# Seven small on-chip tiles are declared later, behind the large buffers of the second phase

## Chip, cores and metric

One core of one Trainium2 chip runs the whole kernel in one launch. The metric is the device time of that launch in microseconds (us). Before the change the median of three runs is 925.29 us (924.96 to 925.52).

## What is computed

The input is 16 samples of 512 rows by 256 float32 values. Each sample goes through a pre-norm linear-attention block with an MLP, a layer norm, a feed-forward block with ternary weights, and a last layer norm:

```
def layernorm(x): return (x - mean(x)) / sqrt(var(x) + 1e-5)      # over the 256 columns

def attn_block(x):                     # 16 heads of 16 columns
    q, k, v = split(affine_norm1(x) @ qkv_w + qkv_b)
    qf, kf  = elu(q) + 1, elu(k) + 1
    y = (qf @ (kf.T @ v)) / max(qf . sum(kf), 1e-6)
    x = x + y @ out_w + out_b
    return x + gelu(affine_norm2(x) @ w1 + b1) @ w2 + b2

x1  = layernorm(src + attn_block(src))
W1q, W2q = ternary(W1), ternary(W2)    # clip(round(W / (mean|W| + 1e-5)), -1, 1)
out = layernorm(x1 + relu(x1 @ W1q.T + b1f) @ W2q.T + b2f)
```

## The kernel before

The kernel works in two phases. In the first, an attention step runs for each of the 16 samples, and its result goes to DRAM (`x_dram`). In the second, an MLP step runs for each sample: the up product of the MLP of sample i+1 (`mlp_up`, L1161), the up product of the ternary block of sample i (`ffn_up`, L1195), the down product of the MLP (`mlp_down`, L1168) and the down product of the ternary block (`ffn_down`, L1226). Each of the five engines has its own instruction list, written by hand, with semaphores between them; nothing is planned by a scheduler, and the order on every engine and queue is the order in the text.

Precision comes from splitting a float32 value into a high and a low part in fp32r (`_h` and `_l` tiles). A product is then two or three matmuls for each chunk: `split_product` (L1039) issues high times high, high times low and low times high. Counted from the loops, each sample has 148 fp32r matmuls that stream 512 columns (36 in the attention step, 48 in `mlp_up`, 32 in `ffn_up`, 32 in `mlp_down`) and 120 that stream 256 columns (24 in `out_projection`, 32 in `mlp_down`, 64 in `ffn_down`). Over 16 samples that is 2368 and 1920. The small products of the attention state (L1082, L1107) and the transposes (L1035, L1245) are float32.

A matmul reads two operands from SBUF: the moving one is streamed through the array, the stationary one is loaded ahead of it (a weight load, engine PEld in the profile). In a row of the profile such as `pH<-x1T_h,w_h` the moving operand stands first, the stationary one behind it.

All SBUF tiles are taken from one stack (`sb`, L61): each lies behind the one declared before it, its size in a partition rounded up to 32 bytes. The tiles of `whole` come first (L68 to L96). The two phases each open a stack of their own on top of them (L100 and L145), so the tiles of phase 1 and phase 2 share the same bytes. The order of declaration is as follows.

- First come the weights (`wqkv`, `wout`, `w1s`, `w2_hl`, `fq1`, `fq2`), `cols`, `ident`, `b1c`, `row_b2`, `row_fb2` and `half4`. The program has `wqkv_h` at byte 16,512, `w1_h` at 32,896, `w2_hl` at 49,280, `fq1` at 65,664, `fq2` at 73,856 and `ident` at 82,176 of each partition. All of these are multiples of 64.
- Then come the seven tiles of the change, from byte 84,800 to 85,088: `last_bn` (96 bytes), `last_mv` (32), `last_veps` and `last_rstd` (16 each, taking 32), `x2_mv` (32), `x2_veps` and `x2_rstd` (16 each, taking 32). That is 288 bytes together.
- Then `minus1`, `warm` and the small tiles of the four layer norms (`bn`, `pair`, `dif`, `var`, `veps`, `nmean`, `rstd`, `nmr`, numbered 0 to 3 for LN_SRC, LN_X, LN_R and LN_Z), up to byte 86,432.
- Then phase 1 (`qkv_raw` at 86,432, `src_sb` at 152,224, `xT_h` at 172,704, `kf` at 189,088, `v_sb` at 193,184, `qf` at 201,440, `kvz` at 206,560, `x_sb` at 220,448 and others) and, over the same bytes, phase 2 (`x_in` at 86,432, `x1T_h` at 98,720, `hT_h` at 106,912, `uT_h` at 160,160, `x2T_h` at 205,216, `o_sb` at 213,408 and others). The large ones all start 32 bytes past a multiple of 64.

`kvz` has rows of 136 values, 544 bytes, so its two chunks start at 206,560 and 207,104, the first 32 bytes past a multiple of 64 and the second on one. `v_sb` has rows of 130 values, so its chunks start at eight different places between multiples of 64.

The seven tiles are used in the last sample alone. There the normalisations run tile by tile: `last_x2_moments` (L914) and `last_x2_normalise` (L924) use the `x2_` tiles on VectorE (DVE in the profile), and `last_output` (L993) and `last_normalise` (L1007) the `last_` tiles. GpSimd (POOL) computes the power for both (L424 and L433). In all other samples `scale` (L250) does that for 128x4 values at a time.

Of the kernel before, what the change touches and what calls it, by code (L numbers as in the profile page):

```python
# [18 lines left out]
P = 128  # L19
# [4 lines left out]
T = N // P  # L24
# [30 lines left out]
def build(nc, src, qkv_w, out_w, w1, w2, fw1, fw2, cols_in, rows_in, const_in, out):  # L55
# [4 lines left out]
    with ExitStack() as whole:  # L60
        def sb(stack, name, shape, dt=F32):  # L61
            return stack.enter_context(nc.sbuf_tensor(name, shape, dt))
# [14 lines left out]
        row_b2 = sb(whole, "row_b2", [P, D])  # L77
        row_fb2 = sb(whole, "row_fb2", [P, D])
        half4 = sb(whole, "half4", [P, T])
        last_bn = sb(whole, "last_bn", [P, T, 6])  # L80
        last_mv = sb(whole, "last_mv", [P, T, 2])
        last_veps = sb(whole, "last_veps", [P, T])
        last_rstd = sb(whole, "last_rstd", [P, T])
        x2_mv = sb(whole, "x2_mv", [P, T, 2])
        x2_veps = sb(whole, "x2_veps", [P, T])
        x2_rstd = sb(whole, "x2_rstd", [P, T])
        minus1 = sb(whole, "minus1", [P, 1])
        warm = sb(whole, "warm", [P, 1])

# [55 lines left out]
        with ExitStack() as ph:  # L145

            x_in = sb(ph, "x_in", [P, T, D])
            r_sb = sb(ph, "r_sb", [P, T, D])
            x1 = sb(ph, "x1", [P, T, D])
            x1T = [sb(ph, f"x1T_{k}", [P, C, N], F32R) for k in "hl"]  # L150

            hT = [sb(ph, f"hT_{k}", [P, M, N], F32R) for k in "hl"]
            z_sb = sb(ph, "z_sb", [P, T, D])

            u_sb = sb(ph, "u_sb", [P, M, N])
            uT = [sb(ph, f"uT_{k}", [P, M, N], F32R) for k in "hl"]
            r2 = sb(ph, "r2", [P, T, D])
            x2 = sb(ph, "x2", [P, T, D])
            x2b = sb(ph, "x2b", [P, T, D])
            x2T = [sb(ph, f"x2T_{k}", [P, C, N], F32R) for k in "hl"]  # L160
            o_sb = sb(ph, "o_sb", [P, T, D])
            last_zs = x1
            last_os = x_in
            last_x2 = r_sb


        pT = whole.enter_context(nc.psum_tensor("pT", [P, C, N], F32))
# [1175 lines left out]
```

## Time and profile before

| | us |
|---|---|
| median of three runs | 925.29 |
| range of the runs | 924.96 to 925.52 |
| the profiled execution's own time | 925.21 |
| its span, first to last instruction | 923.2 |
| granted TensorE clock, mean | 0.999 of full |

The span is what the rows below divide. The profiled execution took 2.0 us more than its span, for what lies around it, and is 0.08 us under the median. PE stands for TensorE's matmuls, DVE for VectorE, ACT for ScalarE, POOL for GpSimd. Matmuls overlap in their pipeline, so how often one is started is read from differences of start times or from the chain that ended last, and not from the duration of one.

### The profile page before, as it was taken

How to read it: one execution, taken by the hardware profiler on the slowest of the kernel's cores; microseconds unless marked ns; L12 is line 12 of the kernel's file. 1: busy time of each engine (PE TensorE's matmuls, PEld its weight loads, DVE VectorE, ACT ScalarE, POOL GpSimd, SP SyncE). 2: the span in 40 equal slices, each digit the busy share in tenths (PEclk: the TensorE clock that was granted, in tenths of full speed). 3: DMA queues.
4: the chain of work that ended last, by engine and by line, in shares of the span. 5: the costliest groups of instructions: out<-in, count | busy, mean ns of one | idle time of the engine just before them, and what ended most of it. 6: DMA issues, size and time to landing. Idle time of an engine off the chain costs nothing.

```text
span 923.2 us, 16036 instructions
## 1 busy us (share of the span) xinstructions
PE 906.9 (98%) x5358; PEld 791.4 (86%) x5358; DVE 680.0 (74%) x1699; ACT 537.6 (58%) x961; POOL 262.9 (28%) x253
## 2 busy tenths in 40 slices
PE   6999999999999999999999999999999999999997
PEld 4888988989888888988888888888988889888886
DVE  6878877879897586776857668586775867768576
ACT  4666656565547456483664747557484564836633
POOL 3235221221330314234042331414224042340421
PEclk9999999999999999999999999999999999999999
DMA  8211121121111101101011010110101011010001
GB/s 285 70 73 65 47 83 54 58 79 46 71 67 47 47 23 47 47 23 68 23 45 45 23 68 23 45 40 28 45 34 57 23 45 45 23 68 23 23 23 47
DMA packets 16158, 48.38 MB, mean 52 GB/s; under 512 B 1664, under 2 KB 5120, under 8 KB 16128
## 3 DMA queue, kind: packets, MB, share of 16 engines
q1 hardware_dynamic: 15712, 47.20, 14.3%
q10 hardware_dynamic: 416, 0.80, 0.2%
q8 instruction: 17, 0.28, 0.1%
q14 instruction: 13, 0.11, 0.0%
HBM read 31.21 MB, written 16.78 MB: 52 GB/s over the span
## 4 chain that ended last, share of the span: by engine, by line
PE 95%; DVE 3%; DMA 1%; ACT 0%; issue 0%; POOLq 0%; POOL 0%; ACTq 0%; DVEq 0%
PE pH L1043 35%; PE pO L1184 13%; PE pO L1223 12%; PE pH L1203 12%; PE pO L1189 7%; PE pT L1035 6%; PE pO L1082 3%; PE pO L1043 3%; PE pT L1107 2%; PE pH L1107 2%; DMA qkv_raw<-qkv_w_dram 1%; DVE kf L675 1%; DVE uT_l L962 0%; DVE fq L780 0%; PE pO L1138 0%
## 5 line engine op out<-in xcount | busy, mean ns | idle before, releaser
L255 POOL TENSOR_TENSOR rstd<-veps,half 128x4 f32<-128x4 f32 x62 | 68.3, 1102 | 586.0 <-DVE veps L248 586.0
L881 DVE TENSOR_TENSOR hT_l<-pH,hT_h 128x512 fp32r<-128x512 f32 x128 | 88.4, 691 | 72.1 <-ACT hT_h L566 72.1
L1184 PE MATMUL pO<-w_hl,hT_h 128*128 128x512 f32 x512 | 136.2, 398 | 0.0
L561 ACT ACTIVATE pH<-pH,b1c 128x512 f32<-128x512 f32 x128 | 84.8, 662 | 64.1 <-PE pH L1043 52.5
L1184 PEld LDWEIGHTS pO<-w_hl,hT_h 128*128 128x128 f32 x512 | 91.6, 188 | 16.9
L599 ACT ACTIVATE u_sb<-pH,cols 128x512 f32<-128x512 f32 x128 | 87.4, 686 | 26.9 <-PE pH L1203 23.7
L452 ACT ACTIVATE x<-r,nmr,rstd 128x256 f32<-128x256 f32 x60 | 31.2, 592 | 121.4 <-POOL nmr L257 121.4
L962 DVE TENSOR_TENSOR uT_l<-u_sb,uT_h 128x512 fp32r<-128x512 f32 x128 | 88.5, 692 | 6.0 <-ACT uT_h L603 1.7
L1043 PE MATMUL pH<-x1T_h,w_h 128*128 128x512 f32 x256 | 81.8, 400 | 0.0
L1043 PE MATMUL pH<-x1T_l,w_h 128*128 128x512 f32 x256 | 80.4, 395 | 0.0
L1043 PE MATMUL pH<-x1T_h,w_l 128*128 128x512 f32 x256 | 80.4, 395 | 0.0
L1203 PE MATMUL pH<-x2T_h,fq 128*128 128x512 f32 x256 | 79.9, 395 | 0.3 <-issue 0.3
L1203 PE MATMUL pH<-x2T_l,fq 128*128 128x512 f32 x256 | 80.0, 395 | 0.0
L566 ACT ACTIVATE hT_h<-pH 128x512 fp32r<-128x512 f32 x128 | 76.8, 600 | 3.6
L1189 PEld LDWEIGHTS pO<-w_hl,hT_l 128*128 128x128 f32 x512 | 69.6, 189 | 5.0
L1189 PE MATMUL pO<-w_hl,hT_l 128*128 128x256 f32 x512 | 70.8, 281 | 0.0
L1223 PE MATMUL pO<-fq,uT_h 128*128 128x256 f32 x496 | 70.1, 282 | 0.8 <-DVE uT_h L957 0.6
L1223 PE MATMUL pO<-fq,uT_l 128*128 128x256 f32 x496 | 68.8, 281 | 0.0
L1223 PEld LDWEIGHTS pO<-fq,uT_h 128*128 128x128 f32 x496 | 64.5, 188 | 2.7 <-DVE uT_h L957 1.0
L1223 PEld LDWEIGHTS pO<-fq,uT_l 128*128 128x128 f32 x496 | 62.9, 188 | 0.0
L988 DVE TENSOR_TENSOR z_sb<-pO,x2b 128x512 f32<-128x512 f32 x30 | 20.8, 693 | 56.2 <-PE pO L1223 56.2
L1203 PEld LDWEIGHTS pH<-x2T_h,fq 128*128 128x128 f32 x256 | 47.7, 187 | 12.4 <-issue 0.7
(150 smaller groups left out, 1905.9 us busy)
## 6 DMA issues: line engine op xcount, KB each, us to landing
src_sb<-src_dram SPq DMA_DIRECT2D x16, 512.0 KB, 3.3
x_dram<-x_sb SPq DMA_DIRECT2D x16, 512.0 KB, 2.6
x_in<-x_dram SPq DMA_DIRECT2D x16, 512.0 KB, 3.2
r_sb<-src_dram SPq DMA_DIRECT2D x16, 512.0 KB, 3.3
out_dram<-o_sb SPq DMA_DIRECT2D x15, 512.0 KB, 2.7
w_raw<-w_dram SPq DMA_DIRECT2D x2, 1024.0 KB, 8.8
f_raw<-fw_dram SPq DMA_DIRECT2D x2, 1024.0 KB, 8.5
qkv_raw<-qkv_w_dram ACTq DMA_DIRECT2D x1, 768.0 KB, 6.2
```

Source lines behind the costliest of these rows:

```text
L255: nc.gpsimd.tensor_tensor(rstd[n][:], veps[n][:], half4[:], ALU.pow).then_inc(scale_done[n], 1)
L561: nc.scalar.activation(pH[:, m % 4], pH[:, m % 4], ACT.Gelu, bias=b1c[:, m:m + 1]).then_inc(g_done, 1)
L566: nc.scalar.activation(hT[0][:, m], pH[:, m % 4], ACT.Copy).then_inc(hh_done, 1)
L599: nc.scalar.activation(u_sb[:, m], pH[:, m % 4], ACT.Relu, bias=cols[:, COL_FB1 + m:COL_FB1 + m + 1]).then_inc(u_done, 1)
L881: nc.vector.tensor_tensor(hT[1][:, m], pH[:, m % 4], hT[0][:, m].bitcast(F32), ALU.subtract).then_inc(hl_done, 1)
L962: nc.vector.tensor_tensor(uT[1][:, m], u_sb[:, m], uT[0][:, m].bitcast(F32), ALU.subtract).then_inc(ul_done, 1)
L1035: mm = nc.tensor.transpose(pT[:, c, t * P:(t + 1) * P], src_tile[:, t, c * P:(c + 1) * P], ident[:])
L1043: mm = nc.tensor.matmul(out_ap, lhs(a, w, c), rhs(a, w, c), start=n == 0 and c == 0, stop=n == 2 and c == chunks - 1)
L1184: return nc.tensor.matmul(pO[:, t % 2], hT[0][:, m, t * P:(t + 1) * P], w2_hl[:, m], start=m == 0, stop=m == M - 1)
L1189: nc.tensor.matmul(pO[:, t % 2, 0:D], hT[1][:, m, t * P:(t + 1) * P], w2_hl[:, m, 0:D], start=False, stop=False)
L1203: mm = nc.tensor.matmul(pH[:, m % 4], fq1[:, c, m * P:(m + 1) * P], x2T[a][:, c], start=a == 0 and c == 0, stop=a == 1 and c == C - 1)
L1223: return nc.tensor.matmul(bank, uT[a][:, m, t * P:(t + 1) * P], fq2[:, m], start=a == 0 and m == 0, stop=a == 1 and m == M - 1)
```

## The change

The seven declarations leave the `whole` stack and go to the end of the stack of phase 2, behind `o_sb`. No instruction is added, removed, moved or reshaped, and no wait changes.

```
@@ -77,13 +77,6 @@
         half4 = sb(whole, "half4", [P, T])
-        last_bn = sb(whole, "last_bn", [P, T, 6])
-        last_mv = sb(whole, "last_mv", [P, T, 2])
-        last_veps = sb(whole, "last_veps", [P, T])
-        last_rstd = sb(whole, "last_rstd", [P, T])
-        x2_mv = sb(whole, "x2_mv", [P, T, 2])
-        x2_veps = sb(whole, "x2_veps", [P, T])
-        x2_rstd = sb(whole, "x2_rstd", [P, T])
         minus1 = sb(whole, "minus1", [P, 1])
@@ -162,6 +155,13 @@
             last_zs = x1
             last_os = x_in
             last_x2 = r_sb
+            last_bn = sb(ph, "last_bn", [P, T, 6])
+            last_mv = sb(ph, "last_mv", [P, T, 2])
+            last_veps = sb(ph, "last_veps", [P, T])
+            last_rstd = sb(ph, "last_rstd", [P, T])
+            x2_mv = sb(ph, "x2_mv", [P, T, 2])
+            x2_veps = sb(ph, "x2_veps", [P, T])
+            x2_rstd = sb(ph, "x2_rstd", [P, T])
```

Everything declared behind `half4` moves down by 288 bytes, which is four times 64 and 32 more. The weights, `cols`, `ident`, `b1c`, the two rows and `half4` stay. By that arithmetic `x_in` and `qkv_raw` go to 86,144, `x1T_h` to 98,432, `x_sb` to 220,160, and the seven tiles lie from 217,216 to 217,504.

## Rows read from the trace of the kernel before

**Rows 1.** The page: each engine's busy time and instructions.

```profile
PE 906.9 (98%) x5358; PEld 791.4 (86%) x5358; DVE 680.0 (74%) x1699; ACT 537.6 (58%) x961; POOL 262.9 (28%) x253
```

**Rows 2.** Windows: start, phase 1, phase 2, tail; length, busy us, PE clock, DMA.

```profile
0.00:14.60 14.60, 6.88 (x20) 4.45 (x21) 9.84 (x27) 4.75 (x8) 6.21 (x13) 1.00 0.74 253
14.60:297.80 283.20, 280.34 (x1788) 249.51 (x1789) 231.08 (x592) 171.91 (x337) 75.65 (x96) 1.00 0.20 72
297.80:901.90 604.10, 603.83 (x3458) 523.89 (x3457) 424.15 (x1041) 351.73 (x600) 177.37 (x138) 1.00 0.11 38
901.90:923.20 21.30, 15.82 (x97) 13.56 (x95) 14.96 (x41) 9.22 (x16) 3.68 (x6) 0.97 0.14 50
```

**Rows 3.** Chain that ended last, by engine (section 4 of the page).

```profile
PE 95%; DVE 3%; DMA 1%; ACT 0%; issue 0%; POOLq 0%; POOL 0%; ACTq 0%; DVEq 0%
```

**Rows 4.** The chain in time: start us, us, what; one attention, one MLP step.

```profile
167.06 5.59 PE pH L1043 x24
...
183.70 5.59 PE pH L1043 x24
...
431.13 8.40 PE pH L1043 x36
439.53 0.87 PE pT L1035 x8
...
443.19 7.47 PE pH L1203 x32
...
451.84 1.87 PE pO L1184 x8
...
456.29 0.87 PE pT L1035 x8
...
462.79 7.58 PE pO L1223 x64
470.36 0.70 PE pH L1043 x3
```

**Rows 5.** Timeline of PE in an attention step: start us, us, instructions.

```profile
165.04 1.09 PE L1107 MATMUL pH<-kvz,qf 128*128 128x136 f32 x8
165.97 1.09 PE L1107 MATMUL pT<-kvz,qf 128*128 128x136 f32 x8
```

**Rows 6.** The instructions of L1107: duration ns min/median/max, first and last start.

```profile
L1107 PE MATMUL pT<-kvz,qf x128: 279/279/383, 29.4 to 285.5; 128*128 128x136 f32 x128
```

**Rows 7.** Groups of DVE and ACT instructions by form: busy us, mean ns.

```profile
L962 DVE TENSOR_TENSOR uT_l<-u_sb,uT_h 128x512 fp32r<-128x512 f32 x128 | 88.5, 692 | 6.0 <-ACT uT_h L603 1.7
L957 DVE CAST uT_h<-u_sb 128x512 fp32r<-128x512 f32 x124 | 52.2, 421 | 0.0
L845 DVE TENSOR_TENSOR wout_l<-out_raw,wout_h 128x512 fp32r<-128x512 f32 x1 | 0.7, 693 | 0.0
L843 DVE CAST wout_h<-out_raw 128x512 fp32r<-128x512 f32 x1 | 0.4, 417 | 0.0
```

**Rows 8.** Timeline of POOL and ACT in an MLP step: LN_Z, LN_X, LN_R.

```profile
433.62 1.02 POOL L255 TENSOR_TENSOR rstd<-veps,half 128x4 f32<-128x4 f32 x1 [0.84 <-DVE veps L248]
447.55 1.38 POOL L255 TENSOR_TENSOR rstd<-veps,half 128x4 f32<-128x4 f32 x1 [10.27 <-DVE veps L248]
465.19 1.01 POOL L255 TENSOR_TENSOR rstd<-veps,half 128x4 f32<-128x4 f32 x1 [15.51 <-DVE veps L248]
...
451.29 2.07 ACT L452 ACTIVATE x<-x_in,nmr,rstd 128x256 f32<-128x256 f32 x4
466.50 2.08 ACT L452 ACTIVATE x<-r,nmr,rstd 128x256 f32<-128x256 f32 x4 [8.66 <-POOL nmr L257]
```

**Rows 9.** The first transfer on the chain: start us, us, what.

```profile
1.20 6.25 DMA qkv_raw<-qkv_w_dram
```

**Rows 10.** Timeline of POOL in the tail, the power of the last sample.

```profile
915.23 0.54 POOL L433 TENSOR_TENSOR last_rstd<-last_veps,half 128x1 f32<-128x1 f32 x1 [9.39 <-DVE last_veps L1004]
...
919.89 0.64 POOL L433 TENSOR_TENSOR last_rstd<-last_veps,half 128x1 f32<-128x1 f32 x1 [1.25 <-DVE last_veps L1004]
```

## The prediction

> **What bounds the kernel now.** I read the engines' busy times first: the matmuls are busy for 906.9 of 923.2 us [rows 1]. Then I cut the span into stages. Between 14.60 and 901.90 us PE lacks 2.86 us in phase 1 (283.20 less 280.34) and 0.27 us in phase 2 (604.10 less 603.83), at the full granted clock; only the first 14.60 us and the last 21.30 us have larger holes, 7.7 and 5.5 us [rows 2]. The chain that ended last says the same: 95% PE, 3% DVE, 1% DMA [rows 3]. So the time is the number of matmuls times the spacing at which they start, plus a start that hangs on the first weights and DVE, and a tail that hangs on DVE and POOL. An edit that issues no other instruction can move the time in three places alone: the spacing, the start, the tail.
>
> The spacing of fp32r matmuls is read from the chain [rows 4]. The 36 of L1043 in the MLP take 8.40 us, 233.3 ns each; the 32 of L1203 take 7.47 us, 233.4 ns; the 24 of L1043 in the attention step take 5.59 us, 232.9 ns; the 8 of L1184 take 1.87 us, 233.8 ns. All stream 512 columns. The 64 of L1223 take 7.58 us, 118.4 ns, for 256 columns.
>
> **The change part by part.** Nothing is issued, removed or moved on any engine or queue, DMAs included, and no wait is added. What changes is addresses: everything declared behind `half4` goes down by 288 bytes, and the seven tiles go up to 217,216. The weights stay. Since 288 is 4 x 64 + 32, the large moved tiles go from 32 bytes past a multiple of 64 to a multiple of 64. Whatever the change does to the time, it does through that.
>
> *Moving operand of a matmul, after the shift on a multiple of 64.* The trace has both cases already. `x1T` and `x2T` are moved tiles, 32 bytes off now, and stream at 233.3 and 233.4 ns. `wqkv` (the 24 of the attention step) and `w2_hl` (L1184) are weights on multiples of 64 and stream at 232.9 and 233.8 ns [rows 4]. A row has two decimals in us, so 5.59 over 24 is good to 0.2 ns and 7.47 over 32 to 0.2 ns. The gain of an even start lies between 0.5 ns for a matmul (233.4 less 232.9) and a loss of 0.5 ns (233.8 less 233.3, though over 8 matmuls the rounding alone is 0.6 ns). Moved tiles are the moving operand in 12 + 48 + 32 = 92 matmuls of a sample, 1472 in all, so these ends are 0.7 us either way. I take 0, as the two signs contradict each other within the rounding.
>
> *Stationary operand.* It is 32 bytes off in the attention step's 24 (`xT`) and in L1184, L1189 and L1223 (`hT`, `uT`), and even in `mlp_up` and L1203 (`w1`, `fq1`). These are the same rows with the roles exchanged, so they give the same 0.5 ns either way, now for 56 x 16 = 896 matmuls of 512 columns: 0.4 us either way. For 256 columns the trace has no even stationary operand; there the weight loads sit behind matmuls that fill the engine, and I take the same 0.5 ns for 1920, 1.0 us either way, and 0 as the value.
>
> *Float32 matmuls.* The rows of `kvz` are the trace's own experiment: chunk 0 starts 32 bytes off, chunk 1 on a multiple of 64, in alternation, both against `qf`, which is 32 bytes off. All 128 records into `pT` have a minimum and a median of 279 ns [rows 6], and 8 of them start in 0.93 us, 116.3 ns each [rows 5]. The shift exchanges the two chunks. Cost 0.
>
> *VectorE.* A cast into an unmoved tile (`wout_h`) took 417 ns, into a moved tile (`uT_h`) 421 ns; the subtraction into `wout_l` 693 ns and into `uT_l` 692 ns [rows 7]. So the bound is 4 ns gained for a cast, 1 ns either way for a subtraction. These lie beside PE, which is never short of them between 14.60 and 901.90 us [rows 2]. Without that cover, in the tail, the loop at L951 puts four casts and eight subtractions in line: 0.02 us. ScalarE, with its 351.73 us of work inside 604.10 us [rows 2], stands beside PE in the same way; I give it the same 4 ns, on the four copies of L603 in the tail, 0.02 us.
>
> *GpSimd's powers.* The 32 bytes change the parity of the small tiles: LN_SRC and LN_R (`veps0`, `veps2`) start 32 bytes off now, LN_X and LN_Z on a multiple of 64. In an MLP step the powers took 1.02 us (LN_Z), 1.38 (LN_X) and 1.01 (LN_R) [rows 8]. Even LN_Z and odd LN_R agree, and the two even ones differ, so the 1.38 of LN_X does not come from the parity. If it did come from its address and passed to another norm, that is 0.36 us. For LN_R it would be covered: its normalisation ends at 466.50 + 2.08 = 468.6, and the transposes that need it start at 439.53 + 39.23 = 478.8 (one step is 470.36 less 431.13) [rows 4, 8]. LN_X has the shortest slack, from 451.29 + 2.07 = 453.4 to 456.3 in the same rows, 2.9 us. Cost 0, and still 0 with the bound.
>
> *The seven tiles themselves.* They are used in the last sample alone, where the last power took 0.64 us and the first 0.54 [rows 10]. One of them is in line at the end, so 0.1 us either way. They lie over bytes of `yT_l` in phase 1, last read some 600 us earlier; no wait arises.
>
> *Transfers.* The first weights are in line at the start, 6.25 us [rows 9]; later transfers have PE's work in front of them. No row has the same transfer at another start byte. I bound it at 2% either way, 0.1 us, since 32 of 3,072 bytes in a row is 1%.
>
> The Trainium skill, "DMA: Bandwidth & Descriptors", section on how a descriptor splits into AXI transactions, says that a transaction starts at a multiple of 256 bytes and that bytes in front of a start that is off it are fetched for nothing. By that rule `x_sb`, 32 bytes off now and on a multiple afterwards, saves one transaction of 17 on each row of its store, and `qkv_raw`, 160 off and then 128, saves none. The store has no waiter that PE depends on, so the sum would stay at 0 by the rule too. No row here shows the split.
>
> **The sum.** 925.21 us of the profiled execution plus 0 is 925.2 us. It stands 0.08 us under the median of the runs, which is less than their own spread of 0.56 us. The ends of the parts, with one sign throughout, are 0.7 + 0.4 + 1.0 + 0.1 + 0.1 + 0.1 = 2.3 us; three of these are roundings that need not agree, so I take about two thirds, 1.6 us. A measurement of this kernel can tell about 0.2%, or 1.85 us, from no change.
>
> **Rivals.**
>
> *Faster, the large one: both operands even.* In each fp32r product of the trace exactly one operand is a moved tile, so no row shows both on a multiple of 64. A float32 record streams 136 columns in 116.3 ns [rows 5], 0.855 ns a column; if it sweeps its columns twice (my reading), a sweep costs 0.43 ns a column and a 512-column fp32r matmul would be 219 ns, where 233.3 is seen. If the odd operand were what costs the other 14 ns, and the half for 256 columns (118.4 to 109.4), the change gives back 2368 x 14.3 + 1920 x 9.0 = 51 us: 874 us. Against it: the excess is the same whether the odd operand is the moving or the stationary one [rows 4], and float32 has both odd and shows none. Chance 0.02.
>
> The Trainium skill, "TensorE: Matmul & The Clock Gate", section "Wait — 56ns, not 53.3ns?", says that matmuls back to back start N/2.4 + 2.5 ns apart at the full clock, 216 ns for 512 columns, against 233.3 in the trace. If the change restored that rule the sum would be 925.2 less 2368 x 17.5 and 1920 x 9.2 ns, or 866 us; the trace of before disagrees with the rule by 8%, and does so for even moving operands too.
>
> *Faster, the small one: one tick of a start.* With an odd start each fp32r matmul could need one more fetch. I price a fetch by the finest step that the chain resolves, about 1 ns: 4288 x 1 ns = 4.3 us, 920.9 us. It decides from 0.43 ns a matmul (1.85 us over 4288). Against it are the rows of even and odd moving operands; for it, that the odd stationary operand is there in the even cases. Chance 0.05. With the large one and 0.01 for the unforeseen, faster is 0.08.
>
> *Slower: the two reads of PE meet.* Now the moving operand and the next weight load start 32 bytes apart modulo 64; afterwards both start on a multiple of 64. If that makes the two reads meet at the same place of the memory once for each fp32r matmul, at the same 1 ns and from the same 0.43 ns on, the time is 929.5 us. Against it: `kf` and `v_sb`, `qf` and `kvz` (chunk 0) are equal modulo 64 now, and in L1107 chunk 0 costs no more than chunk 1 [rows 6]. For it: those are float32, at half the rate. Chance 0.05; with 0.02 for the GpSimd powers landing on the path after all, slower is 0.07.
>
> *It does nothing at all*, because all addresses keep what matters. That is my forecast, 0.85, within 0.2%.
>
> **How the numbers follow.** The predicted time is the forecast's, 925.2. The range is that of the bounds, 1.6 us either way: 923.6 to 926.8. It leaves out the rivals (0.15) and a little of the forecast's own edge, so it holds about 8 in 10.
>
> **What would show it right or wrong.** In the profile after: the 36 of L1043 at 8.40 us, the 32 of L1203 at 7.47, the 64 of L1223 at 7.58, and steps of 39.23 us, all to 0.01 or 0.02. If L1043 reads 7.9 the large rival holds; 8.36 or 8.44 would be the small ones. A time that moves with these rows unchanged would have to sit in the first 14.6 or the last 21.3 us, and would show there as a longer first transfer or a longer power. The prediction is wrong if the MLP step and the attention step (16.64 us, 183.70 less 167.06 [rows 4]) together change by more than 0.1 us, as about 16 of each make up the time.

## The result and the profile after

The changed kernel takes 917.78 us (median of four runs, 916.46 to 917.87), against 925.35 us before: a ratio of 0.9915 with a 95% interval of 0.9898 to 0.9933, so 7.6 us faster. No change was forecast. The profiled execution took 916.46 us, 1.3 us under its median; its span is 8.8 us shorter than that of before.

Its mean granted TensorE clock was 1.0, where the other three runs had 0.997. What 0.997 stands for is seen in another run, e4 of the next section, whose large products start at the same spacings. The windows of e4 and then of the changed kernel (length, busy us, granted clock, DMA):

```profile
276.40:279.80 3.40, 3.40 (x18) 3.40 (x17) 2.43 (x5) 1.96 (x4) 0.00 (x0) 0.50 0.00 0
276.40:279.80 3.40, 3.40 (x31) 3.40 (x31) 2.89 (x7) 3.18 (x6) 0.00 (x0) 1.00 0.00 0
```

In e4 the granted clock is at its lower level, 1.2 and not 2.4 GHz, for these 3.4 us, and PE has 18 matmuls there instead of 31. In the 10 us before, PE was busy for 8.03 us in e4 and for 8.06 us in the changed kernel, so these rows don't show why the clock fell in one and not in the other. The two runs of e4 took 917.98 us (clock 0.997) and 916.49 us (0.999). So the addresses are worth 8.8 us, and in three of four runs some 1.4 us of it went back through the clock, if their 0.997 is the same stretch.

Busy time on the page of the changed kernel, to be set against [rows 1]:

```profile
span 914.4 us, 16036 instructions
PE 896.5 (98%) x5358; PEld 793.1 (87%) x5358; DVE 679.2 (74%) x1699; ACT 537.1 (59%) x961; POOL 263.0 (29%) x253
```

PE alone lost 10.4 us of work, with as many instructions. DVE, ACT and POOL are where they were, within 0.8 us. The chain that ended last, in time (start us, us, what), answers to [rows 4]:

```profile
1.20 6.38 DMA qkv_raw<-qkv_w_dram
...
166.12 5.49 PE pH L1043 x24
...
182.59 5.49 PE pH L1043 x24
...
427.81 8.19 PE pH L1043 x36
436.00 0.87 PE pT L1035 x8
...
439.61 7.25 PE pH L1203 x32
...
448.04 1.84 PE pO L1184 x8
...
458.91 7.67 PE pO L1223 x64
466.59 0.47 PE pH L1043 x2
```

Read these against the rows of before by the same counts. The 36 of the MLP's up product take 8.19 us and not 8.40, the 32 of the ternary up product 7.25 and not 7.47, the 24 of the attention step 5.49 and not 5.59. The 64 of 256 columns go the other way, 7.67 and not 7.58. The transposes are float32 and stay at 0.87. An MLP step, from one L1043 to the next, falls from 39.23 to 38.78 us, an attention step from 16.64 to 16.47. With some 15 of each that is an estimate of 15 x 0.45 + 15 x 0.17 = 9.3 us, against 8.8 between the two spans; the first transfer took 0.13 us more. So the gain is in how often PE starts a matmul.

GpSimd's power shows nothing of the exchanged parity. Timeline of POOL, the same three norms as in [rows 8]:

```profile
430.30 1.02 POOL L255 TENSOR_TENSOR rstd<-veps,half 128x4 f32<-128x4 f32 x1 [0.97 <-DVE veps L248]
...
443.96 1.38 POOL L255 TENSOR_TENSOR rstd<-veps,half 128x4 f32<-128x4 f32 x1 [9.98 <-DVE veps L248]
...
461.31 1.01 POOL L255 TENSOR_TENSOR rstd<-veps,half 128x4 f32<-128x4 f32 x1 [15.22 <-DVE veps L248]
```

### The profile page after: what moved, and what is told of

It is laid out like the page before. It is cut to its first block, busy times and chain, and to the rows that moved or that the text cites. A ratio compares the mean times of both kernels' runs of the same rounds, so it can differ in the third digit from the quotient of the medians.

```text
span 914.4 us, 16036 instructions
## 1 busy us (share of the span) xinstructions
PE 896.5 (98%) x5358; PEld 793.1 (87%) x5358; DVE 679.2 (74%) x1699; ACT 537.1 (59%) x961; POOL 263.0 (29%) x253
## 4 chain that ended last, share of the span: by engine, by line
PE 94%; DVE 4%; DMA 1%; ACT 1%; issue 0%; POOLq 0%; POOL 0%; ACTq 0%; DVEq 0%
PE pH L1043 34%; PE pO L1184 13%; PE pO L1223 13%; PE pH L1203 12%; PE pO L1189 7%; PE pT L1035 6%; PE pO L1082 3%; PE pO L1043 3%; PE pT L1107 2%; PE pH L1107 2%; DVE kf L675 1%; DMA qkv_raw<-qkv_w_dram 1%; DVE uT_l L962 0%; DVE fq L780 0%; DVE k L670 0%
## 5 line engine op out<-in xcount | busy, mean ns | idle before, releaser
L1043 PE MATMUL pH<-x1T_h,w_h 128*128 128x512 f32 x256 | 80.6, 396 | 0.0
L1043 PE MATMUL pH<-x1T_h,w_l 128*128 128x512 f32 x256 | 79.0, 390 | 0.0
L1203 PE MATMUL pH<-x2T_h,fq 128*128 128x512 f32 x256 | 78.5, 390 | 0.4 <-issue 0.4
L1043 PE MATMUL pH<-x1T_l,w_h 128*128 128x512 f32 x256 | 78.9, 390 | 0.0
L1203 PE MATMUL pH<-x2T_l,fq 128*128 128x512 f32 x256 | 78.4, 389 | 0.0
L1203 PEld LDWEIGHTS pH<-x2T_h,fq 128*128 128x128 f32 x256 | 47.7, 188 | 10.9 <-ACT x2T_h L446 0.8
```

Source lines behind the costliest of these rows:

```text
L1043: mm = nc.tensor.matmul(out_ap, lhs(a, w, c), rhs(a, w, c), start=n == 0 and c == 0, stop=n == 2 and c == chunks - 1)
L1203: mm = nc.tensor.matmul(pH[:, m % 4], fq1[:, c, m * P:(m + 1) * P], x2T[a][:, c], start=a == 0 and c == 0, stop=a == 1 and c == C - 1)
```

## The experiments

In all of them a **shift** is how many bytes the made tiles (those of the two phases) lie above their place in the changed kernel, and **D** is the start of the moving tile less the start of the weights it meets, modulo 256. In the changed kernel D is 0 for all large products but `out_projection` (128). Where the made tile is the moving operand (both up products, the attention step's q), D is the shift. Where it is the stationary one (k and v, both down products), D is 256 less the shift, and for `out_projection` 128 less the shift. The kernel before has shift 288; in it the small tiles of the norms lie 288 bytes up too, while in e1 to e3 and e5 to e7 they stay where the change put them.

### Which addresses, and which rule

The theories were: 1, each operand must itself start on a multiple of 64; 2, the distance of the two operands modulo 64 counts; 3, the same modulo something larger; 4, the place of the seven small tiles.

```
# e1: 288, e2: 32, e3: 64, e5: 96, e6: 128, e7: 192 bytes, behind the small tiles of `whole`
+        pad = sb(whole, "pad", [P, bytes // 4])
# e4: ahead of everything, weights too
+        pad = sb(whole, "pad", [P, 8])
         wqkv = [sb(whole, f"wqkv_{k}", [P, C, 3 * D], F32R) for k in "hl"]
```

> The changed kernel with 288 bytes of padding ahead of the two phases: the large tiles have the addresses of the kernel before, the seven small tiles stay behind. If the place of the large tiles is the cause (theories 1, 2 and 3): 925 us, up product 8.40 us for 36, ternary up product 7.47 us for 32. If the place of the seven tiles themselves is the cause (theory 4): 918 us, 8.19 and 7.25 us.

> Made tiles 32 bytes up from the changed kernel, weights where they were. Theory 1 (each operand must itself start on a multiple of 64) and theory 2 (what counts is the distance of the two operands modulo 64): 925 us, 8.40 us for the 36. Theory 3 (the distance counts modulo something larger than 64): any other value, as 32 and 288 then differ.

> Made tiles 64 bytes up from the changed kernel. Theories 1 and 2: 918 us, 8.19 us for the 36, as in the changed kernel. Theory 3: another value, between 8.0 and 8.5 us.

> The changed kernel with 32 bytes ahead of the very first tile, so that weights and made tiles all move together, both now 32 bytes off a multiple of 64. Theory 1 (absolute starts): 925 us or more, 8.40 us for the 36. Theories 2 and 3 (distance of the two operands): 918 us, 8.19 us.

Chain in time of shift 288 (e1), where the seven tiles stay behind; L1044 and L1204 are the lines L1043 and L1203 of the kernel before:

```profile
431.12 8.40 PE pH L1044 x36
...
443.18 7.47 PE pH L1204 x32
```

The same of e4, everything 32 bytes up:

```profile
429.33 8.19 PE pH L1044 x36
...
441.13 7.25 PE pH L1204 x32
```

And of shift 64 (e3):

```profile
429.64 8.40 PE pH L1044 x36
...
441.68 7.32 PE pH L1204 x32
...
460.99 7.54 PE pO L1224 x64
```

The first fence has the rows of before to 0.01 us, and 925.37 us (ratio 1.000, interval 0.9991 to 1.001), so theory 4 falls: the place of the seven tiles, and that of the small tiles of the norms, is worth nothing. In the second, all operands are 32 bytes off a multiple of 64 and yet start as in the changed kernel, 917.2 us over two runs; theory 1 falls. The third parts the two that are left: modulo 64 nothing has changed, but the MLP's up product is back at 8.40 and the ternary up product lies between. So the distance counts modulo more than 64. Then the period:

> Made tiles 96 bytes up from the changed kernel. If all distances that are 32 off a multiple of 64 are one class, as the runs at 32 and 288 bytes suggest: 925.4 us and 233.1 ns a start in both up products. If the distance counts modulo 128 or 256 for these too: another spacing, between 227 and 236 ns.

> Made tiles 128 bytes up. The run at 64 bytes had other spacings than the changed kernel (232.2 against 227.4 ns in the MLP's up product, 114.1 against 119.5 ns for the low half of its down product), so the period is over 64. If it is 128: 917.8 us, 227.4 and 119.5 ns. If it is 256: other values for both.

> Made tiles 192 bytes up. If the period is 128: 919.2 us, 232.2 and 114.1 ns, as at 64 bytes. If it is 256: other values.

The table has the times and, for each product, the mean difference of two start times within its runs (first and last left out), over all samples, in ns. At shift 0 and 192 most runs have the stretch at half clock (mean clock 0.997); the one run without it took 916.46 and 921.35 us.

```
shift  us      up 512   ternary up 512   down high 512   down low 256   ternary down 256   k,v 512
  0    917.78  227.4    226.9            231.3           119.5          120.0              229.1
 32    925.51  233.1    233.3            233.4           118.3          118.3              233.1
 64    919.15  232.2    228.9            233.7           114.1          117.8              233.2
 96    923.80  233.4    233.4            234.0           117.7          117.4              234.3
128    925.40  232.2    233.1            232.2           118.0          119.9              232.5
192    922.99  233.3    233.3            229.9           117.7          117.8              229.5
288    925.37  233.1    233.3            233.4           118.3          118.3              233.1
```

Shifts 0, 64, 128 and 192 all differ, so neither 64 nor 128 is the period; 32 and 288 agree in every column, so 256 is one. The class "32 off a multiple of 64" is not quite one class either: shift 96 is 1.7 us faster than 32, mainly through `out_projection` (116.8 ns against 119.8) and the ternary down product (117.4 against 118.3).

### One product alone

```
+        pad0 = sb(whole, "pad0", [P, 8])
         fq1 = sb(whole, "fq1", [P, C, F], F32R)
+        pad1 = sb(whole, "pad1", [P, 56])
```

> The ternary up product's weights alone 32 bytes up; everything behind them 256 bytes up, all else at the distances of the changed kernel modulo 256. If the cost arises in each product from the distance between its own moving tile and its own weights: the ternary up product goes from 226.9 to 233.2 ns a start, 512 x 6.3 ns = 3.2 us, so 921.0 us, and the MLP's up product stays at 227.4 ns. If it arises from the bytes being even or odd for the chip as a whole, or from other engines' accesses to the made tiles: 917.8 us and no product changes.

It took 921.09 us. Its chain in time, L1045 and L1205 being the two up products:

```profile
429.78 8.19 PE pH L1045 x36
...
441.59 7.46 PE pH L1205 x32
```

Only the ternary up product, whose weights were moved, is back at the spacing of before; its neighbour, with the same made tiles around it, keeps 8.19. The time, 3.3 us above the changed kernel's, came out within 0.1 us of what that product alone was expected to cost.

### TensorE alone

The next kernel has no other engine at work while PE runs. Each line is one block; `w` and `m` are the bytes by which the weights and the moving tile are moved up, and D is `m` less `w`:

```
+ for k in range(64):
+     mm = nc.tensor.matmul(pH[:, k % 4, 0:cols],
+                           wts[:, w // 4 + k % 8 * 128:w // 4 + k % 8 * 128 + 128],
+                           mov[:, m // 4 + k % 2 * 512:m // 4 + k % 2 * 512 + cols], start=True, stop=True)
```

> This kernel leaves out all of the reference's work: after two transfers and two copies only TensorE runs, 27 blocks of 64 fp32r matmuls, each block at one distance in bytes between the start of the moving tile and the start of the weights. If the moving stream and the load of the next weights meet in the memory: the blocks of 512 columns start 227 ns apart at distance 0, 233 at 32, 96, 160 and 224, 229 to 233 at 64, 128 and 192; both tiles 32 bytes up gives 227 again, distance 256 as well; weights of 64 and 32 columns shorten the load and bring every distance nearer to 216 ns. If the loss comes from writes of the other engines into the same tiles: all blocks start about 216 ns apart, as no other engine runs.

Timeline of PE; L92 to L99 are 512 columns at D of 0, 32, ... 224, L100 to L107 the same for 256 columns. The spacing is the difference of two lines' starts over 64.

```profile
25.07 14.67 PE L92 MATMUL pH<-mov,wts 128*128 128x512 f32 x64
39.57 15.10 PE L93 MATMUL pH<-mov,wts 128*128 128x512 f32 x64
54.51 14.82 PE L94 MATMUL pH<-mov,wts 128*128 128x512 f32 x64
69.17 15.09 PE L95 MATMUL pH<-mov,wts 128*128 128x512 f32 x64
...
143.89 7.84 PE L100 MATMUL pH<-mov,wts 128*128 128x256 f32 x64
151.57 7.71 PE L101 MATMUL pH<-mov,wts 128*128 128x256 f32 x64
...
189.43 7.42 PE L106 MATMUL pH<-mov,wts 128*128 128x256 f32 x64
196.69 7.73 PE L107 MATMUL pH<-mov,wts 128*128 128x256 f32 x64
204.26 14.70 PE L108 MATMUL pH<-mov,wts 128*128 128x512 f32 x64
218.79 15.09 PE L109 MATMUL pH<-mov,wts 128*128 128x512 f32 x64
233.73 14.68 PE L110 MATMUL pH<-mov,wts 128*128 128x512 f32 x64
248.25 14.99 PE L111 MATMUL pH<-mov,wts 128*128 128x512 f32 x64
...
293.07 14.90 PE L114 MATMUL pH<-mov,wts 128*64 128x512 f32 x64
307.81 14.94 PE L115 MATMUL pH<-mov,wts 128*64 128x512 f32 x64
```

D of 0 gives (39.57 - 25.07) / 64 = 226.6 ns, D of 32 gives 14.94 / 64 = 233.4, D of 64 gives 14.66 / 64 = 229.1. Both tiles 32 bytes up (L108) gives 14.53 / 64 = 227.0. The weights 64 bytes up and the moving tile in place (L109, D of 192) gives 14.94 / 64 = 233.4, and the moving tile 256 bytes up (L110) 14.52 / 64 = 226.9, as at D of 0: it is the distance that counts, and its period is 256. These are the values of the ternary up product in the full kernel (226.9, 233.3 and 228.9 at D of 0, 32 and 64), with nothing else running, so other engines' accesses are not the cause. Not every product of the full kernel follows: at D of 64 the MLP's up product has 232.2, and at D of 0 k and v have 229.1 and the high half of the down product 231.3. For 256 columns D of 0 costs 7.68 / 64 = 120.0 and D of 192 (L106) 113.4: the best distance for one length is a bad one for another. Dropping the first eight intervals of each block, the steady means are 226.7, 233.3, 229.0, 233.3, 233.3, 234.3, 233.3, 233.3 for 512 columns and 120.0, 117.8, 117.8, 120.0, 118.7, 117.3, 113.3, 118.3 for 256.

One expectation failed here: weights of 64 columns (L114) have 14.74 / 64 = 230.3 ns at D of 0, more than weights of 128, and 230.8 at D of 32; weights of 32 have 231.7 and 233.1. None comes near 216 ns. A loss in proportion to the number of weight columns is out.

> TensorE alone again, all of the reference's work left out, blocks of 48 to 64 matmuls. The shorter weights of the run before did not bring the spacing down, so a loss in proportion to the load is out. What is left: each stream of columns starts only at slots some 6.7 ns apart, and the two start addresses settle which slot. Then the spacing falls in steps, not in proportion, from 512 over 508, 504, 500, 496, 488 to 480 columns at distance 0 (226.7 ns down to about 213.3 in one or two steps); with distances of 16 off a multiple of 32 it stays within 226 to 237 ns. If the weights' address counts, then weights that alternate between distance 0 and 32 give a spacing between 226.7 and 233.3; if only the step from one moving tile to the next counts, they give 226.7 and the alternating moving tile gives 233.3. With the access pattern of the ternary down product at distance 192 I expect 117.8 ns, as in the full kernel, and not 113.3, if higher address bits count too.

Timeline of PE in that run; L120 is 480 columns at D of 0, L121 has weights that alternate between 0 and 32 bytes up, L122 a moving tile that does, L123 the same weights each time, L124 both operands the same each time, L125 the same with D of 32; 48 matmuls each:

```profile
245.61 10.56 PE L120 MATMUL pH<-mov,wts 128*128 128x480 f32 x48
256.01 11.44 PE L121 MATMUL pH<-mov,wts 128*128 128x512 f32 x48
267.29 11.21 PE L122 MATMUL pH<-mov,wts 128*128 128x512 f32 x48
278.33 11.06 PE L123 MATMUL pH<-mov,wts 128*128 128x512 f32 x48
289.23 11.04 PE L124 MATMUL pH<-mov,wts 128*128 128x512 f32 x48
300.11 11.37 PE L125 MATMUL pH<-mov,wts 128*128 128x512 f32 x48
```

Alternating weights cost 11.28 / 48 = 235.0 ns with the moving tiles untouched, more than either distance by itself; an alternating moving tile costs 11.04 / 48 = 230.0. So both addresses count. With the same weights each time the spacing stays at 10.90 / 48 = 227.1, and with both operands the same each time it is 10.88 / 48 = 226.7 at D of 0 and 233.3 (steady mean) at D of 32. So the loss needs no change of address from one matmul to the next. The expected steps in the length did not show cleanly: steady means are 226.7 ns at 512 columns, 227.7 at 508, 226.7 at 504, 223.4 at 500, 223.3 at 496, 220.0 at 488, 216.6 at 480. Some neighbours are equal and 508 is slower than 512, which no proportional cost gives, but a single step of 6.7 ns is not there either. At D of 192 and the ternary down product's access pattern TensorE alone took 113.3 ns, and not the 117.8 expected from higher address bits.

### A distance for each product, and what stayed open

```
 # e10: hT up 192, uT up 96, yT up 192; e12: uT up 64; e13: hT and uT up 64; e14: uT up 144
+            pad_y = sb(ph, "pad_y", [P, 48])
             yT = ...
+            pad_h = sb(ph, "pad_h", [P, 48])
             hT = ...
+            pad_u = sb(ph, "pad_u", [P, 40])
             uT = ...
+            pad_x = sb(ph, "pad_x", [P, 40])
             x2T = ...
```

> The changed kernel with the distance chosen for each product from the runs so far, by padding: hT 192 bytes up (down product 229.9 + 117.7 ns for a pair, not 231.3 + 119.5), uT 96 up (117.4 ns, not 120.0), yT 192 up (116.8, not 118.7), the others as they are. If each product has its own cost: 512 x 3.2 + 1024 x 2.6 + 384 x 1.9 = 5.0 us less than the changed kernel, 912.8 us. If the costs are not independent: 917.8 us or in between.

It took 913.23 us, ratio 0.986 (0.9834 to 0.9886) to the kernel before: by the medians 4.6 of the 5.0 us expected, by the runs without the stretch at half clock (912.32 and 912.80 against 916.46) 3.7 to 4.1. The three variants:

> As the version with own distances, but uT 64 bytes up and not 96, so the moving tile lies 192 bytes ahead of the weights modulo 256. If TensorE alone settles it: 113.3 ns a start in the ternary down product, 1024 x 4.0 = 4.1 us less, 909.1 us. If the order of work around it decides (the run with all made tiles 64 up had 117.8 ns there): 117.8 ns and 913.6 us.

> hT and uT both 64 bytes up. The MLP's down product as in the run with all made tiles 64 up: 233.7 + 114.1 ns a pair against 229.3 + 116.6, 512 x 1.9 = 1.0 us more; the ternary down product 113.3 ns if its entry from the low half's spacing lets it fall into the same beat, else 117.8: 910 or 914.6 us.

> uT 144 bytes up from the changed kernel, hT 192: distance 112, the other one at which TensorE alone started 256 columns every 113.3 ns. If TensorE alone settles it: 113.3 ns, 909.1 us. If not: 117 to 120 ns, 913 to 916 us.

They took 911.98, 914.08 and 915.53 us. The 909.1 us of a ternary down product at 113.3 ns was not reached, and e12 also missed the 913.6 of the other case. Chain in time of e12, L1227 being the ternary down product:

```profile
426.60 8.19 PE pH L1047 x36
...
438.42 7.25 PE pH L1207 x32
...
457.58 7.54 PE pO L1227 x64
```

The 64 take 7.54 us, 117.8 ns each, in e12 and e13 alike, and 119.8 ns in e14 (mean of start differences): none of them reaches the 113.3 ns that TensorE alone has at the same D. That e12 is still faster than e10 comes from other products: the low half of the MLP's down product went from 116.6 to 115.6 ns and the high half from 229.3 to 228.9, though their distances are the same in both. So the costs of the products are not independent. The last run asked for a reason.

> TensorE alone, all of the reference's work left out: eleven blocks of 48 matmuls of 256 columns at distance 192, each behind nine matmuls of another length or distance, and a twelfth block that accumulates 16 at a time into one half of a bank as the down product does. If one distance has several steady beats and the entry picks one: some blocks start every 113.3 ns and others every 117.8 ns. If a distance has one beat and the full kernel's 117.8 ns comes from the accumulation: eleven blocks at 113.3 ns, the twelfth at 117.8. If it comes from the other engines: all twelve at 113.3.

Timeline of PE; nine matmuls, then 48 of 256 columns at D of 192, and so on. L95, L97 and L99 are 512 columns at D of 0, 32 and 64:

```profile
29.55 2.20 PE L95 MATMUL pH<-mov,wts 128*128 128x512 f32 x9
31.59 5.82 PE L96 MATMUL pH<-mov,wts 128*128 128x256 f32 x48
37.24 2.26 PE L97 MATMUL pH<-mov,wts 128*128 128x512 f32 x9
39.34 5.62 PE L98 MATMUL pH<-mov,wts 128*128 128x256 f32 x48
44.80 2.23 PE L99 MATMUL pH<-mov,wts 128*128 128x512 f32 x9
46.87 5.81 PE L100 MATMUL pH<-mov,wts 128*128 128x256 f32 x48
```

The blocks L96, L98 and L100 have the same code, length and distance, and take 5.65, 5.46 and 5.65 us (next start less own start). Of the eleven, five ran steadily at 113.3 ns (behind 512 columns at D of 32 and 96, 256 columns at 0 and 32, 488 columns) and six at 117.8, none in between and none changing over. The accumulating one had 117.8 too, but behind an entry that gives 117.8 without accumulation. So one distance has at least two steady beats, and which one a block takes changes with the matmuls in front of it. The full kernel's 117.8 ns is one of the two. Which matmuls in front of it would give the other was not found: in e13 the low half before it ran at 114.1 ns and it stayed at 117.8. The 119.8 of e14 is neither, and stays open. What is inside the memory or the array that makes the beats is not shown by any run here.

## Why the prediction was wrong

- What bounds the kernel held: PE, by the number of matmuls times their spacing. That only the spacing, the start or the tail could move was right, and it moved the spacing.
- **Moving and stationary operand: the step that failed.** I compared products whose moving tile was even with products whose moving tile was odd, found 232.9 to 233.8 ns for all [rows 4], and took 0 with 0.5 ns as the bound. But the two cases were the same case: exactly one operand of each pair was a made tile, so all of them had a distance 32 off a multiple of 64. Which operand was odd was varied, and the quantity that counts was not. The text saw that no row had both operands even and then let rows that could not speak to it set the price. Measured, 512 columns went from between 233.0 and 233.4 ns to 227.4 (`mlp_up`), 226.9 (`ffn_up`), 227.7 (q), 229.1 (k and v) and 231.3 ns (the down product's high half), and 256 columns from 118.3 to 119.5 and 120.0 in the down products and from 119.8 to 118.7 in `out_projection`. Together these are about 9.3 us where the sum has 0. By the prediction's own sign, both steps together fell by 0.62 us and not by less than 0.1.
- The bound for 256 columns, 0.5 ns either way, was too small and its sign was open: it is 1.7 ns slower in `ffn_down`, 1024 x 1.7 = 1.7 us given back.
- The ends of the parts, 0.7 + 0.4 + 1.0 + 0.1 + 0.1 + 0.1, add up to 2.4 us and not 2.3; two thirds of it are 1.6 all the same.
- *Float32*: the shift cost nothing there, as predicted (0.87 us for 8 transposes in both). The inference from it failed: that float32 with both starts odd shows no excess was held against a gain for fp32r. In every run of the full kernel, whatever the shift, the transposes start 109 ns apart and those of L1107 116 ns apart, for chunk 0 (D of 0) as for chunk 1 (D of 32), so the float32 streams show no dependence on D where the fp32r ones do, and say nothing on fp32r.
- *VectorE, GpSimd, seven tiles*: right. The cast into `uT_h` took 420 ns, before 421; the powers kept 1.02, 1.38 and 1.01 us; e1 shows the seven tiles' place worth nothing. The last `ffn_up` starts at 893.15 of 914.4 us and started at 901.94 of 923.2: the tail is 21.3 us in both.
- *Transfers*: the first took 6.38 us and not 6.25, outside the 0.1 us bound by 0.03. In the other runs it took 5.93 (shift 192) to 6.44 us (shift 32), so one profile each can't tell 0.13 us from chance.
- The large rival's condition, both operands even, was met, but it is not what counts: e4 has both odd and loses nothing, and e6 has both even and takes 925.40 us. Its price was wrong too: 51 us for losing the whole excess over 219 ns. TensorE alone does not go below 226.7 ns for 512 columns at any distance tried, so only 6.6 of its 14.3 ns were to be had, and the 256 columns of the down products lost. The Trainium skill's N/2.4 + 2.5 ns ("TensorE: Matmul & The Clock Gate", section "Wait — 56ns, not 53.3ns?"), 216 ns for 512 columns, was reached by no fp32r block here.
- The small rival was nearest in time, with 4.3 us at 1 ns for each of 4288 matmuls, and that was luck; the mean was 9.3 / 4288 = 2.2 ns. Its reason, one more fetch for an odd start, is refuted by e4, where both operands of every large product start 32 bytes off and nothing is lost.
- The slower rival, that the two reads meet when their distance is 0 modulo 64, named the right quantity, though modulo 64 and not 256. Its sign was wrong for 512 columns and right for the 256 of the down products. The Trainium skill, "SBUF — State Buffer", section "Who interferes with whom", says that PE never waits on anyone. That may hold against other engines, since TensorE alone gives the spacings of the full kernel's ternary up product, but the spacing does depend on the addresses of its own two operands relative to each other.

## What to carry to other kernels

Where PE is the bound and its operands come from two tiles, the byte distance between the moving and the stationary tile modulo 256 is a parameter, worth up to 3% of a stream of fp32r matmuls of 512 columns (226.7 to 234.3 ns) and up to 6% at 256 (113.3 to 120.0), and adding or removing a small tile ahead of large ones changes it. Padding adds no instruction: here the best version took 911.98 us against 925.42 in the same runs (ratio 0.986, 0.9843 to 0.9876), of which the change itself brought 7.6 us. Measure the whole kernel with each padding, as one product's distance also moved its neighbours' spacing. When a trace is to show that something does not matter, check that it was varied, and varied alone; here the two operands' parities were tied to each other in every fp32r row.

## What the runs showed of the hardware

- fp32r matmuls of 128 x 128 weights start 226.7 to 234.3 ns apart for 512 columns and 113.3 to 120.0 ns for 256 at distances in steps of 32 bytes, at the full granted clock and with no other engine at work. Steps of 16 bytes off these stayed within 231.1 to 234.7 and 113.3 to 119.9 ns. A distance of 4 bytes cost 236.5 ns. A distance of 256 gave the 226.7 of 0, and 192 gave 233.3 whether the moving tile or the weights were moved.
- The order of the distances is another one for each length: 0 is best for 512 columns (226.7) and worst for 256 (120.0); 192 is bad for 512 (233.3) and best for 256 (113.3).
- The same block at the same distance (192, 256 columns) has two steady spacings, 113.3 and 117.8 ns, and which one it takes changes with the matmuls in front of it.
- float32 matmuls of 128 and 136 columns start 109 and 116 ns apart at every distance that was run.
